# A two-layer vision tower: patch embedding in six 128-row steps, the causal mask added by VectorE, rank inputs with features in rows

**Profiler page.** One profiled execution on the slowest core, in us unless ns is written; L12 is line 12 of the kernel. 1 busy time (PEld: TensorE's weight loads), 2 busy tenths in 40 slices (PEclk: granted clock), 3 DMA queues, 4 the chain that ended last, 5 costly groups with the idle time before them and its releaser, 6 DMA issues. The chain is left out here.

```text
span 4979.0 us, 127158 instructions
## 1 busy us (share of the span) xinstructions
PE 4620.7 (93%) x41344; PEld 3756.8 (75%) x41344; DVE 3096.4 (62%) x7253; ACT 2408.9 (48%) x4414; POOL 1868.4 (38%) x2948
## 2 busy tenths in 40 slices
PE   5899999999999999999999999999999999999996
PEld 4677777777777777777777777777777777777774
DVE  4556666666666666666656656656666666666653
ACT  1444544544544544554554555445445455455452
POOL 2333443443433433433433433433333434333331
PEclk8899999999999999999999999999999999999997
DMA  3344444444544544544544544554444444444431
GB/s 65 67 87 89 86 86 88 88 85 87 89 84 86 89 85 86 88 87 84 89 87 85 89 87 84 89 88 80 88 90 81 88 89 84 87 89 86 86 80 41
DMA packets 504371, 419.97 MB, mean 84 GB/s; under 512 B 115646, under 2 KB 485445, under 8 KB 504318
## 3 DMA queue, kind: packets, MB, share of 16 engines
q1 hardware_dynamic: 468798, 337.86, 32.7%
q0 software_dynamic: 24576, 77.09, 12.7%
q10 hardware_dynamic: 10944, 4.33, 0.5%
HBM read 118.61 MB, written 21.80 MB: 28 GB/s over the span
## 5 line engine op out<-in xcount | busy, mean ns | idle before, releaser
L1185 DVE TENSOR_REDUCE mx<-ps 98x4 f32<-98x788 f32 (+2 forms) x1536 | 1288.1, 870 | 579.9 <-PE ps L695 575.8
L990 ACT ACTIVATE P<-ps 99x788 f32<-99x788 f32 (+2 forms) x1536 | 1082.2, 742 | 218.9 <-PE ps L722 195.2
L541 PE MATMUL ps<-w_s,xb 112*98 112x192 f32 x4096 | 774.2, 343 | 34.1 <-DVE xb L1268 33.7
L722 PE MATMUL ps<-Qs,Ks 99*99 99x197 bf16 (+2 forms) x6144 | 665.8, 245 | 134.9 <-DMA Qs<-mT 97.7
L695 PE MATMUL ps<-Ks,Qs 96*98 96x197 bf16 (+2 forms) x6144 | 738.2, 243 | 54.1 <-DVE mx L1185 30.8
L722 PEld LDWEIGHTS ps<-Qs,Ks 99*99 99x99 bf16 (+1 forms) x6144 | 534.5, 127 | 329.5 <-issue 205.9
L413 POOL CAST parts<-rest 128x396 bf16<-128x396 f32 x384 | 197.7, 515 | 1544.4 <-DVE rest L1178 1544.4
L541 PEld LDWEIGHTS ps<-w_s,xb 112*98 112x98 f32 x4096 | 721.7, 258 | 59.5 <-issue 53.3
L695 PEld LDWEIGHTS ps<-Ks,Qs 96*99 96x99 bf16 (+1 forms) x6144 | 550.9, 126 | 132.6 <-DVE mx L1185 80.5
L743 PE MATMUL ps<-P,V 128*32 128x197 f32 x12288 | 614.9, 318 | 37.6 <-POOL P L450 33.9
L980 ACT ACTIVATE O<-ps 128x197 f32<-128x197 f32 x768 | 258.2, 336 | 636.1 <-PE ps L743 626.6
(11 more groups left out here) (99 smaller groups left out, 6539.7 us busy)
## 6 DMA issues: line engine op xcount, KB each, us to landing
Qs<-parts SPq DMA_DIRECT2D x768, 99.0 KB, 3.3
Ks<-parts SPq DMA_DIRECT2D x768, 99.0 KB, 3.5
xb<-in_x POOLq DMA_DIRECT2D x384, 196.0 KB, 7.3
Qs<-parts SPq DMA_DIRECT2D x768, 49.5 KB, 2.7
Ks<-parts SPq DMA_DIRECT2D x768, 49.5 KB, 2.3
packed<-O SPq DMA_DIRECT2D x512, 74.2 KB, 2.7
spread<-inv_dram SPq DMA_DIRECT2D x512, 74.2 KB, 2.3
out<-outb SPq DMA_DIRECT2D x256, 73.5 KB
```

Source lines behind the costliest of these rows:

```text
L541: mm = pe.matmul(ps[0:HALF, 6 + b, a * D:(a + 1) * D], xb[:, b, 7 * a:7 * a + 7, q:q + PATCH * (GRID - 1) + 1:PATCH], w1_s[:, q, :], start ...
L722: mm = pe.matmul(ps[0:r, 2 * z + h // 2, c0 + lo:c0 + TOK], Ks[s][0:SR + PARTS, hd, tile_cols(2 * b + a)], Qs[s][0:SR + PARTS, hd, image_c ...
L990: nc.scalar.activation(dst, score_slot(z, ROWS[a], lo, TOK - lo), ACT.Exp, scale=SCALE).then_inc(exp_done[s].sem, 1)
L1185: dve.tensor_reduce(mx[0:ROWS[a], b, a, GH * g:GH * (g + 1)].rearrange("p (k h) -> p k h", k=2), score_slot(z, ROWS[a], 0, keys), AX_X, AL ...
```

**Old kernel.**

| what | before |
|---|---|
| time, median of 3 (lowest to highest) | 4974.27 us (4966.73 to 4984.15) |
| time of the profiled execution | 4980.65 us |
| its span | 4979.0 us |
| TensorE matmul (PE) busy | 4620.7 us (93%) |
| TensorE weight load (PEld) busy | 3756.8 us (75%) |
| VectorE (DVE) busy | 3096.4 us (62%) |
| ScalarE (ACT) busy | 2408.9 us (48%) |
| GpSimd (POOL) busy | 1868.4 us (38%) |
| granted TensorE clock, mean | 0.977 |

**Task.**

```python
h = patches @ W1 + b1                        # (128, 196, 768) @ (768, 192)
h = gelu(layernorm(h) * ln_w + ln_b) @ W2 + b2
h = concat([cls_tok, h], axis=1)             # 197 tokens
# attention 1: 12 heads of 16, causal
score = q @ k.T / sqrt(16) + where(triu(k=1), -1e9, 0)
h = h + (softmax(score) @ v) @ wo.T
# attention 2: not causal, its q, k, v corrected by a gated mixture of 8 experts of rank 16
xf = layernorm(h)
probs = softmax(xf @ Wg.T + bg)              # the two largest stay: combine, (tokens, 8)
hw = (einsum('td,erd->ter', xf, A) + ba) * combine[:, :, None]
qkv = xf @ Wqkv.T + bqkv + 2 * (einsum('ter,eor->to', hw, Bm) + combine @ bb)
h = h + (softmax(q @ k.T / 4) @ v) @ Wproj.T + bproj
```

**Modification.** Five things change, and the order of the calls on every engine with them.

1. Patches: `xb` now has 128 used rows and the matmuls run over six columns of each patch rather than eight. A fourth load of x brings the last eight columns of channel 2; DVE copies three blocks instead of one. The bias is a bf16 matmul of its own, in three parts of rows 0, 32 and 64 of 65.
2. The causal matmul goes. DVE adds an fp32 mask and takes the maximum in one instruction for each head; the sum is written to a tile `masked` that nobody reads.
3. The gate logits are eight columns for each tile and are read from PSUM. The rank inputs `hA` are computed with features in rows; the combine weights are transposed, spread to the 128 rows by a matmul with a 0/1 matrix `sel`, and multiplied in by DVE. The transposes of `hw` go.
4. The fills of the tiles at the start move from DVE to GpSimd.
5. Each engine's list of calls is another ("new layout"): which score slot a unit gets, and where patches, projections, gating and remainders stand between the attention's units.

```diff
             def patch(n, b, a, *held):
...
-                for q in range(QH):
-                    mm = pe.matmul(ps[0:HALF, 6 + b, a * D:(a + 1) * D],
-                                   xb[:, b, 7 * a:7 * a + 7, q:q + PATCH * (GRID - 1) + 1:PATCH],
-                                   w1_s[:, q, :], start=(q == 0), stop=(q == QH - 1))
+                dst = ps[0:HALF, 6 + b, a * D:(a + 1) * D]
+                pe.matmul(dst, ones_b[:, :], b1_s[:, :], start=True, stop=False)
+                for q in range(STEPS):
+                    mm = pe.matmul(dst, xb[:, b, 7 * a:7 * a + 7, q:q + PATCH * (GRID - 1) + 1:PATCH],
+                                   w1_s[:, q, :], start=False, stop=(q == STEPS - 1))
...
-            def gate(n, b, *held):
...
-                    dst = ps[0:TR, 6 + b, 256 * a:256 * a + ER + EXPERTS]
-                    pe.matmul(dst, nT2[0:FC, 0, cols], wgl_s[0:FC, 0, :], start=True, stop=False)
-                    mm = pe.matmul(dst, nT2[0:FC + 1, 1, cols], wgl_s[0:FC + 1, 1, :], start=False, stop=True)
+            def gate(n, *held):
...
+                for t in range(4):
+                    cols = slice(t * TR, (t + 1) * TR)
+                    dst = ps[0:TR, 6, t * EXPERTS:(t + 1) * EXPERTS]
+                    pe.matmul(dst, nT2[0:FC, 0, cols], wgl_s[0:FC, 0, ER:], start=True, stop=False)
+                    mm = pe.matmul(dst, nT2[0:FC + 1, 1, cols], wgl_s[0:FC + 1, 1, ER:], start=False, stop=True)
...
+            def expert_in(n, *held):
...
+                pe.matmul(ps[0:ER, 7, 0:PT], wgl_s[0:FC, 0, 0:ER], nT2[0:FC, 0, :], start=True, stop=False)
+                pe.matmul(ps[0:ER, 7, 0:PT], wgl_s[0:FC + 1, 1, 0:ER], nT2[0:FC + 1, 1, :],
+                          start=False, stop=True).then_inc(hA_mm.sem, 1)
+
+            def spread_comb(n, *held):
...
+                pe.matmul(ps[0:ER, 5, 0:PT], sel_s[:, :], combT[:, :], start=True, stop=True).then_inc(sel_mm.sem, 1)
...
                 for t in range(4):
-                    pe.transpose(ps[0:ER, 4, t * TR:(t + 1) * TR], hw[:, t, :], id_s[0:TR, 0:TR])
-                    mm = pe.transpose(ps[0:1 + EXPERTS, 5, t * TR:(t + 1) * TR], comb[:, t, :], id_s[0:TR, 0:TR])
+                    mm = pe.transpose(ps[0:1 + EXPERTS, 4, t * TR:(t + 1) * TR], comb[:, t, :], id_s[0:TR, 0:TR])
...
-            def causal(z, a, which):
...
-                    pe.matmul(dst[:, :, a * ROWS[0]:a * ROWS[0] + r], idb_s[0:r, 0:r],
-                              mask_s[0:r, which, 0:r].unsqueeze(1).to_broadcast([r, 2, r]), start=True, stop=False,
-                              skip_group_check=True)
...
             def maximum(s, n, u, z):
...
-                dve.tensor_reduce(mx[0:ROWS[a], b, a, GH * g:GH * (g + 1)].rearrange("p (k h) -> p k h", k=2),
-                                  score_slot(z, ROWS[a], 0, keys), AX_X, ALU.max).then_inc(max_done[s].sem, 1)
+                if s == 1:
+                    dve.tensor_reduce(mx[0:ROWS[a], b, a, GH * g:GH * (g + 1)].rearrange("p (k h) -> p k h", k=2),
+                                      score_slot(z, ROWS[a], 0, keys), AX_X, ALU.max).then_inc(max_done[s].sem, 1)
+                    return
...
+                for h in range(GH):
+                    last = dve.tensor_tensor_reduce(masked[0:r, half + h, 0:keys],
+                                                    ps[0:r, 2 * z + h // 2, (h % 2) * TOK:(h % 2) * TOK + keys],
+                                                    mask_s[0:r, a, 0:keys], 1.0, -BIG, ALU.add, ALU.max,
+                                                    accum_out=mx[0:r, b, a, GH * g + h:GH * g + h + 1])
+                last.then_inc(max_done[s].sem, 1)
...
-                dve.tensor_tensor(hw[:, :, :].rearrange("p t (e k) -> p t e k", e=EXPERTS),
-                                  gs[:, :, 0:ER].rearrange("p t (e k) -> p t e k", e=EXPERTS),
-                                  comb[:, :, 1:1 + EXPERTS].unsqueeze(3).to_broadcast([HALF + 1, 4, EXPERTS, RANK]),
-                                  ALU.mult).then_inc(hw_done.sem, 1)
+            def weigh(n):
...
+                dve.tensor_tensor(hwT[:, :], ps[0:ER, 5, 0:PT], hA[:, :], ALU.mult).then_inc(hw_done.sem, 1)
...
             def copy_x(n, b):
...
-                dve.tensor_copy(dst, src).then_inc(x_copied[b].sem, 1)
+                px = xb[:, b, :, :].rearrange("p g (j q) -> p g j q", q=PATCH)
+                dve.tensor_copy(px[64:96, :, :, 0:6], px[0:32, :, :, 6:12])
+                dve.tensor_copy(px[96:128, :, :, 0:4], px[0:32, :, :, 12:16])
+                dve.tensor_copy(px[96:128, :, :, 4:6], px[32:64, :, :, 6:8]).then_inc(x_copied[b].sem, 1)
```

More of the change, by code:

```diff
@@ L127, in vit_tower @@
         idb_s = sb("idb_s", [128, 128], BF16)
[L128 removed]
+        mask_s = sb("mask_s", [HALF + 1, 2, TOK])
+        masked = sb("masked", [HALF + 1, 2 * GH, TOK])
         rank_s = sb("rank_s", [HALF + 1, EXPERTS])
[L131 removed]
+        xb = sb("xb", [128, 2, GRID, IMG])
         h0n = sb("h0n", [HALF, 4, D])
@@ L182, in vit_tower @@
         weights_in = cnt("weights_in", 0)
-        bias_row = cnt("bias_row", 0)
+        b1_in = cnt("b1_in", 0)
+        b1_cut = cnt("b1_cut", 0)
+        ones_set = cnt("ones_set", 0)
         init_done = cnt("init_done", 0)
         wait_held = cnt("wait_held", 0)
-        x_in = [cnt(f"x_in{b}", CHANNELS * 16) for b in range(2)]
+        x_in = [cnt(f"x_in{b}", (CHANNELS + 1) * 16) for b in range(2)]
         x_copied = [cnt(f"x_copied{b}", 1) for b in range(2)]
@@ L522, in _ @@
                 body(i)
+                if i == -3:
+                    fills = [(gT[:, :, :], 0.0), (V[0][:, :, :, :], 0.0), (V[1][:, :, :, :], 0.0),
+                             (mx[:, :, :, :], 0.0), (comb[:, :, :], 1.0), (O[0][:, :, :], 1.0), (O[1][:, :, :], 1.0),
+                             (lg[:, :, :], 0.0), (Ks[0][SR:SR + PARTS, :, :], 1.0), (Ks[1][SR:SR + PARTS, :, :], 1.0),
+                             (nT2[:, :, :], 1.0), (P[:, :, :], 0.0),
+                             (V[0][:, :, :, HD:HD + 1], 1.0), (V[1][:, :, :, HD:HD + 1], 1.0),
+                             (packed[0][:, :, :], 1.0), (packed[1][:, :, :], 1.0)]
+                    assert len(fills) == N_INIT
+                    for k, (dst, value) in enumerate(fills):
+                        pool.memset(dst, value).then_inc(init_done.sem, 1)
+                        pool.wait_ge(init_done.sem, k + 1)
             with pool.Fori(LOOP_FROM, LOOP_TO) as i:
@@ L755, in body @@
                 i3 = i + 3
+                if live(i_1):
+                    av(1, i_1, 5, ((mT_copied[0], i1, 1), (hw_done, i0, 1), (av_copied[1], i_1, 4),))
+                if live(i1):
+                    pass1(0, i1, 11, 0, ((max_done[0], i1, 10),))
+                    pass2(0, i1, 0, 0, 1, ((max_done[0], i1, 11),))
                 if live(i2):
-                    patch(i2, 0, 1)
-                if live(i_1):
-                    av(1, i_1, 5, ((mT_copied[0], i1, 1), (hwT_copied, i0, 2), (av_copied[1], i_1, 4),))
+                    patch(i2, 1, 0, ((v_copied[0], i1, 2),))
@@ L769, in body @@
                 if live(i2):
-                    patch(i2, 1, 1)
+                    second(i2, 0, ((v_copied[1], i0, 1), (gelu_done, i2, 2),))
                 if live(i1):
-                    pass2(0, i1, 1, 1, 1, ((exp_done[0], i1, 2),))
+                    pass2(0, i1, 3, 1, 1, ((exp_done[0], i1, 7),))
+                    av(0, i1, 2, ((av_copied[0], i1, 1),))
+                    pass2(0, i1, 4, 0, 0, ((max_done[1], i0, 3), (exp_done[0], i1, 6),))
+                    pass2(0, i1, 4, 1, 1, ((exp_done[0], i1, 8),))
@@ L782, in body @@
[L782 to L790, removed]
@@ L905, in body @@
                 if live(i2):
-                    pass1(0, i2, 10, 0, ((max_done[0], i2, 9),))
-                    pass1(0, i2, 11, 1, ((max_done[0], i2, 10),))
+                    pass1(0, i2, 9, 0, ((max_done[0], i2, 8),))
+                    pass1(0, i2, 10, 1, ((max_done[0], i2, 9),))
+                if live(i3):
+                    patch(i3, 0, 1)
             pe.wait_ge(w1_in.sem, 16)
-            pe.wait_ge(bias_row.sem, 1)
+            pe.wait_ge(b1_cut.sem, 10)
             for i in range(-3, LOOP_FROM):
@@ L1101, in body @@
                 if live(i0):
-                    exps(1, i0, 4, 1, 1, ((av_mm[1], i0, 3),))
-                    copy_av(1, i0, 3)
-                    exps(1, i0, 5, 0, 0, ((av_mm[1], i0, 4),))
+                    exps(1, i0, 3, 1, 0, ((av_mm[1], i0, 2),))
+                if live(i1):
+                    copy_hA(i1)
+                if live(i0):
+                    copy_av(1, i0, 2)
+                    copy_av(1, i0, 3)
+                if live(i1):
+                    copy_comb(i1)
+                if live(i0):
+                    exps(1, i0, 4, 0, 1, ((av_mm[1], i0, 3),))
+                    exps(1, i0, 4, 1, 0, ((av_mm[1], i0, 3),))
+                    exps(1, i0, 5, 0, 1, ((av_mm[1], i0, 4),))
+                if live(i1):
```

(113 more changed lines are left out.)

406 lines of the change are left out of this document (208 added, 198 removed).

**After the run.** New time over old: 1.0827, so slower.

The changed kernel takes 5382.08 us (median of 4, 5372.21 to 5392.02) against 4970.5 us of the kernel before (median of 4): a ratio of 1.0827 with a 95% interval of 1.0809 to 1.0844, 412 us more. The forecast was 4730 us, faster.

What follows compares the result with a forecast made beforehand. The prediction took TensorE to bound the kernel: 4974 us less 330 of its work gives 4645, plus about 85 us of new waits makes 4730 us, range 4590 to 4950.

Steps and rivals of the forecast that it cites:

- where I had added 85: New waits, from slower DVE maxima lengthening the score chain and a gating chain one hop longer: about 85 us added.
- where I had said 330: TensorE's total saving, subtracted from 4974 us to give 4645; the parts were summed as some 285 to 370 us less.
- TensorE bounds the kernel, so less work for it is less time: TensorE, busy 4620.7 of 4979.0 us, sets the time; the change is worth what it takes from it, if DVE copes.
- The gating part is about even: Gating on TensorE: wide gate and hw transposes go, two fp32 matmuls of 396 columns and one selector come; about even.
- The patch term: Patch matmuls on TensorE: eight fp32 steps become six, 193 us less; bf16 bias steps give 40 back; 155 us saved.
- The causal term: Causal matmuls on TensorE disappear: 264.8 us covered, but overlapping their neighbours, so counted as 130 to 215 us saved.
- DVE is not the bound: DVE rises from 3096.4 to some 3520 us busy, still below TensorE's 4300.
- The masked instructions: First attention's maxima on DVE: four instructions of 360 or 260 ns, 1.44 or 1.04 us a unit, about 360 us more.
- The three copies of x: Copies of x on DVE grow from 1568 to 2352 elements per partition: about 0.5 us more for 128, 65 us.
- The strongest way to the other side: Masked maximum costs about 600 ns, not 310; DVE, over 4400 us, becomes the bound; near 5100 us; slower overall 0.16.

**Why the prediction was wrong.**

The main cause of the measured outcome: the change took 184 us of work from TensorE, but TensorE then stood still for 353 us more and lost 238 us more to half clock. I split the span of each profile by its matmul records: a matmul is charged from its start to the next one's start or its own end; what is left between the first and the last is idle; half of the charged time that falls into stretches granted at half clock is lost to the clock; the rest is the work at full clock. Differences to the kernel before (span 4979.0 us), in us:

| kernel | span | work at full clock | TensorE idle | lost to half clock |
|---|---|---|---|---|
| the change | +391 | -184 | +353 | +238 |
| the change, one unit of scores (four heads of half an image) and the transposed maxima earlier | +279 | -173 | +249 | +214 |
| patches in six steps alone | +185 | -155 | +134 | +208 |
| the same, with matmuls that nobody reads in two waits | +130 | +71 | -18 | +80 |
| masked maximum alone | +15 | -96 | +99 | +12 |
| new gating alone | +204 | +109 | +30 | +65 |
| the same, with a gate of 128 columns | +183 | +135 | +5 | +44 |
| all parts, calls in the order of before | +297 | -155 | +295 | +168 |

(Up to 16 us of each lie at the start and the end.) Put alone into the kernel before, the patch part cost 182 us, the gating 211 and the mask 11, together 404; all parts in the old order cost 317, so their losses are not simply added. The new order of the calls cost about 90 more: 29 us less work, but 58 us more idle and 70 us more lost to the clock, with a wait of 85 us for the maxima that VectorE cuts into bf16 parts, where the old order has 2.

The forecast was 4730 us, and the 652 us above it are, term by term, some 268 us of waits (353 where I had added 85), 238 us of clock (no term) and 146 us of work that was not saved (184 where I had said 330).

- **TensorE bounds the kernel, so less work for it is less time.** This step failed. TensorE was busy 93% of the time, but part of the work removed from it was the filler behind a transfer, that of the first attention's row maxima. From its issue to the matmul that waits for it, this transfer took 9.2 us before, and TensorE had work for 7.5 us of them; in the changed kernel it took 9.9 us, with work for 6.05; with the shorter patches alone 10.4 us, with work for 6.4 (medians of the turns in which TensorE waits for it). So with the shorter patches alone TensorE stands still 2.2 us more in such a turn, and about half of that is missing work, half a longer transfer. The 155 us of work saved there came back as 134 us of idle time, and the clock took 208 us besides.
- **The clock was no term of my sum.** The mean granted clock went from 0.977 to 0.931, and 238 us went with it. In the 5 us behind the wait for that transfer TensorE ran at half clock for more than 1 us in 59 of 61 turns; before, where the wait was 1.7 us and not 3.85 (medians), in 18 of 58. That the half clock is a cause was shown by adding work: with the shorter patches alone, matmuls whose result nobody reads, put into two of its waits (they cover 255 us), raised the clock from 0.937 to 0.962 and brought the kernel from 5155.66 to 5120.11 us (1.0361 to 1.0305 times the kernel before). By the split they are 226 us of work in place of 152 us of idle time, so without the 128 us that came back from the clock the kernel would have become slower. The Trainium skill (TensorE: Matmul & The Clock Gate, "HAM oscillation — how this bites in real kernels") describes a loop whose matmuls wait for a DMA in every pass and start each next piece at half clock, and takes half the throttled time as the cost, as the split above does. This trace agrees on the clock: it was 0.59 in the 4 us after a wait of 3.84 us.
- **"The gating part is about even."** A mis-sized term: alone it added 109 us of work. Against the old gate and the transposes of the weighted rank inputs, which cover 107 + 102 + 50 = 259 us, I had set three matmuls of 396 columns at about 149 us (half of the 298.4 us that 384 such matmuls cover), and I gave the new gate no price. But short matmuls overlap: the old gate's show 0.40 us for two records and start some 0.24 us apart, so what goes is about 155 us by starts, that is, when each matmul is charged only up to the next one's start. What comes is, at full clock, 150 us for the three matmuls, as priced, and 91 us for the new gate. That makes 87 of the 109 us; the rest is not placed. By the mean over the trace of the new gating alone, an eight-column fp32 record starts 89 ns after the one before it, a 136-column one of before 128 ns: a seventeenth of the columns for 70% of the time. The Trainium skill (same page, "Wait — 56ns, not 53.3ns?") says that matmuls have floors of their own that matter only for small ones; the rows agree that there is one, and do not tell whether it is the matmul's or that of loading its weights, which shows 167 ns a record in both gates.
- **And the small matmuls cost clock.** With the new gating alone the clock fell to half in the stretch of the eight-column gate with no wait above 0.36 us near it. With 128 columns in the same place the half clock there went (133 us to none) and the kernel with the gating alone got faster, 5184.51 to 5159.92 us, although it had 26 us more work: 26 us less idle time and 21 us less lost clock paid for it. Elsewhere in the turn the half clock grew by 105 us, and that is not explained.
- **The patch term came out as work, in part by luck.** The forecast for the patches was 155 us less, and the split shows 155. By starts the fp32 steps gave 175 us where I had said 193, and the bias matmuls cost 27 where I had said 40. **The causal term** is less sure: the causal matmuls took 139 us by starts, inside the 130 to 215 said, but with the mask alone the split shows only 96 us less work; the other 43 are not placed. For the mask alone the time was nearly unchanged (4985.0 us), since 99 us of waits took the place of the matmuls; 85 us for all new waits of the change was far too little against 353.
- **DVE is not the bound; this was judged rightly.** Forecast 3520 us busy, measured 3397, 63% of the span. Two errors in it partly cancel. The masked instructions took what I had estimated (359 and 257 ns, for 360 and 260), but they overlap: they start 0.28 and 0.18 us apart, so a unit takes 1.14 or 0.73 us and not 1.44 or 1.04. The three copies of x take 2.04 us where one took 1.04, so 1.0 us more and not 0.5. The strongest way to the other side that I named, DVE as the bound, is not what happened: the time ended on that side for the reasons above.

What stays open: why the transfer of 13.9 KB takes 9 to 10 us. Its size is not the reason: of a turn's four transfers of this size, the other three are through 1.7 us after their issue (median, by the packet records), while this one's first packet starts 6.7 us after the issue before and 7.3 us in the changed kernel. The DMA engines were busy all through it (share 1.0 to 1.2), with the copies into Qs and Ks and the loads of x, but I took none of them away, and no run separates the shorter patches from the fourth load of x that came with them (HBM reads rose from 118.61 to 143.28 MB with the patch part alone). Also open is why the half clock moved to another place of the turn when the gate was widened. The move of the fills to GpSimd has no run of its own.

**What to carry to other kernels.**

Before crediting work taken from the busiest engine, look at what stands behind that work: if the next matmul waits for a transfer, the work is filler, and removing it bought idle time here and, on TensorE, half clock after it. Price short matmuls by the distance of their starts, not by the time that they cover, and read the granted clock of each stretch, since a mean of 0.931 in place of 0.977 was 238 us here. When a wait is filled, check which wait takes its place: here moving one unit of scores and the transposed maxima earlier cut a wait from 224 to 29 us and the kernel gained only 121 us, because two others grew by 130.

**What the hardware showed that I had not expected.**

- Useless matmuls in a wait made a kernel faster (5155.66 to 5120.11 us), and so did 128 columns in place of 8 (5184.51 to 5159.92 us).
- The masked maximum with its accumulator is two instructions on DVE, 359 ns and 83 ns for 98x197, which overlap: pairs start 0.28 us apart. Adding a mask and taking the maximum of 197 fp32 values in four instructions (1.14 us) cost 17% more than one plain reduction of 788 (0.973 us).
- A copy on DVE of 32 partitions x 1176 took 808 ns where one of 48 x 1568 took 1038, and one of 32 x 392 still took 537: cutting this copy into three was dear.
- Of four transfers of the same 13.9 KB in a turn, three were through 1.7 us after their issue, and the fourth, issued while the DMA engines were full (share 1.0 to 1.2), sent its first packet only 7.3 us after it.
